# Ranking and indirect writes of a mixture of experts moved a step earlier, deeper tile loads, expert sums moved a step later

### Which function is being tuned?

```python
def moe_ff(x, w_gate, w1, b1, w2, b2):
    t = x.reshape(B * T, D)                       # 2048 x 128
    probs = jax.nn.softmax(t @ w_gate, axis=-1)   # 8 experts
    tw, ti = lax.top_k(probs, TOP_K)              # 2 of 8
    tw = tw / jnp.sum(tw, axis=-1, keepdims=True)
    out = jnp.zeros_like(t)
    for e in range(N_EXPERTS):
        we = jnp.sum(jnp.where(ti == e, tw, 0.0), axis=-1)
        h = jax.nn.gelu(t @ w1[e] + b1[e]) @ w2[e] + b2[e]   # 128 -> 512 -> 128
        out = out + we[:, None] * h
    return out.reshape(B, T, D)

h = x + attention(layer_norm(x, ln1_w, ln1_b), w_qkv, b_qkv, w_o, b_o)
return h + moe_ff(layer_norm(h, ln2_w, ln2_b), w_gate, w1, b1, w2, b2)
```

### What does the change do?

- `NX = 4` buffers for tile and weights become `NX = 6` for the X tile and `NW = 5` for the weights; `load` is split into `load_x` and `load_w`. `begin(half)` issues a half's first loads; for the second half this stands before the last three stores of the first.
- The first half's ranking (`do_rank`, `copy_totals`, `first_rows`, `sort_rows`, `name_tiles`) and its `scatter` stand one step earlier; the scatter no longer waits for the expert number of each tile.
- The gates of the last three blocks move into `drain`; the last block's output projection and two of the bias terms move ahead of the first tile. The second half's ranking stands at tiles 8 and 9 where it stood at 12 and 13.
- In the covariance layer the expert sums (`combine`) of blocks 4 to 7 move from the step before the block enters into the step in which it enters.

ScalarE's program follows TensorE's order. The core of the diff:

```diff
-NX, NY, NYG = 4, 3, 8
+NX, NW, NY, NYG = 6, 5, 3, 8
...
+        def timely(u):
+
+            return None if u and LAYERS[u[0]] == "ffn" and u[1] >= NB - 3 else u
...
-            def load(ph, at):
+            def load_x(ph, at):
 
                 half, i = divmod(at, NTL)
                 k = (ph * NAT + at) % NX
                 if i == 0:
                     sp.wait_ge(scattered[half], 16 * GROUPS * (ph + 1))
-                    need(sp, sorted_, ph, half)
                 need(sp, x_turned, ph, at - NX)
                 sp.dma_start(XT[:, k], sorted_u[half][i * P:i * P + P, :]).then_inc(x_in[k], 16)
+
+            def load_w(ph, at):
+
+                half, i = divmod(at, NTL)
+                k = (ph * NAT + at) % NW
+                if i == 0:
+                    need(sp, sorted_, ph, half)
                 e = sp.value_load(EID[0:1, half, i:i + 1], min_val=0, max_val=E - 1)
-                need(sp, hid_act, ph, at - NX)
+                need(sp, hid_act, ph, at - NW)
                 sp.dma_start(W1[:, k], d["w1b"][bass.ds(e, 1)].rearrange("o p f -> (o p) f")).then_inc(w1_in[k], 16)
 
...
-                for at in range(NX - 1):
-                    load(ph, at)
-                for at in range(NAT):
-                    if at + NX - 1 < NAT:
-                        load(ph, at + NX - 1)
-                    store(ph, at)
+                def begin(half):
+                    for i in range(NW - 1):
+                        load_w(ph, half * NTL + i)
+                    for i in range(NX - 1):
+                        load_x(ph, half * NTL + i)
+
+                begin(0)
+                for half in range(2):
+                    for i in range(NTL):
+                        at = half * NTL + i
+                        if i + NX - 1 < NTL:
+                            load_x(ph, at + NX - 1)
+                        if i + NW - 1 < NTL:
+                            load_w(ph, at + NW - 1)
+                        store(ph, at)
+                        if half == 0 and i == NTL - 1 - NY:
+                            begin(1)
...
             def step(u, t, a, m, n, p):
+                u = timely(u)
+                ranks = m and LAYERS[m[0]] == "ffn" and m[1] == NB - 1
...
-                if a and LAYERS[a[0]] == "ffn" and a[1] == NB - 1:
-                    do_rank(a[0] // 2, 0, 1)
+                if ranks:
+                    do_rank(m[0] // 2, 0, 0)
...
+                if ranks:
+                    do_rank(m[0] // 2, 0, 1)
...
+                if u:
+                    do_uT(*u)
...
-                if u:
-                    do_uT(*u)
...
+                if u:
+                    do_gate(*u)
...
-                if i == 0:
-                    do_weT(ph, 0)
                 if i == 1:
+                    do_uT(layer, NB - 3)
+                if i == 2:
+                    do_gate(layer, NB - 3)
                     do_uT(layer, NB - 2)
-                    do_onT(layer, NB - 1)
-                if i == 2:
-                    do_b2(ph, 0)
                 if i == 3:
                     do_gate(layer, NB - 2)
-                    do_wo(layer, NB - 1)
                 if i == 4:
-                    do_weT(ph, 1)
+                    do_uT(layer, NB - 1)
                 if i == 5:
-                    do_b2(ph, 1)
-                if i == 6:
-                    do_weT(ph, 2)
-                if i == 7:
-                    do_uT(layer, NB - 1)
+                    do_gate(layer, NB - 1)
                 if i == 8:
-                    do_b2(ph, 2)
+                    do_rank(ph, 1, 0)
                 if i == 9:
-                    do_gate(layer, NB - 1)
-                if i == 12:
-                    do_rank(ph, 1, 0)
-                if i == 13:
                     do_rank(ph, 1, 1)
-                if i == NTL:
-                    do_weT(ph, 3)
-                if i == NTL + 1:
-                    do_b2(ph, 3)
+                if i in (10, 12):
+                    do_weT(ph, i // 2 - 3)
+                if i in (11, 13):
+                    do_b2(ph, i // 2 - 3)
...
+                do_weT(ph, 0)
                 do_outT(layer, NB - 1)
+                do_weT(ph, 1)
+                do_b2(ph, 0)
+                do_onT(layer, NB - 1)
+                do_b2(ph, 1)
+                do_wo(layer, NB - 1)
                 turn_x(ph, 0)
                 turn_x(ph, 1)
                 hidden(ph, 0)
...
-                    if s == STEPS - DRAIN - 2:
-                        do_rank(ph, 0, 0)
...
+            def late(p):
+
+                return p and p[0] == 2 and p[1] >= HB
+
+            def step(gone, u, t, a, m, n, p, nxt):
+                u = timely(u)
+                ranks = m and LAYERS[m[0]] == "ffn" and m[1] == NB - 1
                 if a:
                     do_max(*a, 7)
-                if a and LAYERS[a[0]] == "ffn" and a[1] == NB - 1:
-                    sort_rows(a[0] // 2, 0)
                 if m:
...
+                if ranks:
+                    copy_totals(m[0] // 2, 0)
...
+                if ranks:
+                    first_rows(m[0] // 2, 0)
...
+                if ranks:
+                    sort_rows(m[0] // 2, 0)
...
-                if nxt:
-                    if nxt[0] == 2:
-                        combine(0, nxt[1])
+                if ranks:
+                    name_tiles(m[0] // 2, 0)
+                if u:
+                    do_gate(*u)
+                if block_of(u) is not None:
+                    choose(*block_of(u))
+                if late(p):
+                    combine(0, p[1])
+                    norm_in(*p)
+                if nxt and not late(nxt):
                     norm_in(*nxt)
...
-                if u:
-                    do_gate(*u)
-                if block_of(gone) is not None:
+                if block_of(gone) == (0, 0) or block_of(gone) == (1, 0):
                     weigh(*block_of(gone))
-                if block_of(u) is not None:
-                    choose(*block_of(u))
...
+                if block_of(u) == (0, 1) or block_of(u) == (1, 1):
+                    weigh(*block_of(u))
...
+            def name_tiles(ph, half):
+
                 tt(past[:], tile_no.unsqueeze(2).broadcast_to([P, NTL, E]),
                    last[:].unsqueeze(1).broadcast_to([P, NTL, E]), ALU.is_ge).then_inc(sorted_.sem, 1)
...
                 if i == 2:
-                    add_b2(ph, 0)
+                    do_gate(layer, NB - 3)
+                    choose(ph, 2)
                 if i == 3:
                     do_gate(layer, NB - 2)
-                    residual(layer, NB - 1)
-                    norm3_in(layer, NB - 1)
+                if i == 4:
+                    weigh(ph, 2)
                 if i == 5:
-                    add_b2(ph, 1)
-                if i == 8:
-                    add_b2(ph, 2)
-                if i == 9:
                     do_gate(layer, NB - 1)
                     choose(ph, 3)
-                if i == 11:
+                if i == 7:
                     weigh(ph, 3)
-                if i == 12:
+                if i == 8:
                     copy_totals(ph, 1)
-                if i == 13:
+                if i == 9:
+                    first_rows(ph, 1)
                     sort_rows(ph, 1)
-                if i == NTL + 1:
-                    add_b2(ph, 3)
+                    name_tiles(ph, 1)
+                if i in (11, 13):
+                    add_b2(ph, i // 2 - 3)
...
-                weigh(ph, 2)
+                add_b2(ph, 0)
+                add_b2(ph, 1)
+                residual(layer, NB - 1)
+                norm3_in(layer, NB - 1)
...
-                need(pool, sorted_, ph, half)
+                need(pool, sorted_, ph, half, 10)
...
-                    if s == STEPS - DRAIN - 1:
+                    if s == STEPS - DRAIN - 2:
                         scatter(ph, 0)
```

More of the change, by code:

```diff
@@ L141, in build @@
         wmean = sb("wmean", [P, 2 * H])
-        W1 = sb("W1", [P, NX, FF + FC])
+        W1 = sb("W1", [P, NW, FF + FC])
         w2 = sb("w2", [P, E * FC, D])
@@ L233, in build @@
         x_in = [sem(f"x_in{k}") for k in range(NX)]
-        w1_in = [sem(f"w1_in{k}") for k in range(NX)]
+        w1_in = [sem(f"w1_in{k}") for k in range(NW)]
         y_out = [sem(f"y_out{k}") for k in range(NY)]
@@ L680, in hidden @@
                 need(pe, x_copied, ph, at)
-                pe.wait_ge(w1_in[n % NX], 16 * (n // NX + 1))
+                pe.wait_ge(w1_in[n % NW], 16 * (n // NW + 1))
                 ring_e.take(pe, ("hid", ph, at))
                 for c in range(FC):
-                    k = mm(act_bank("hid", ph, at)[:, c * P:c * P + P], W1[:, n % NX, c * P:c * P + P],
+                    k = mm(act_bank("hid", ph, at)[:, c * P:c * P + P], W1[:, n % NW, c * P:c * P + P],
                            XTT[:, n % 2, :], start=True, stop=True)
@@ L893, in step @@
                     do_exp(*a, 3)
-                    do_exp(*a, 4)
                 if u:
@@ L897, in step @@
```

(61 more changed lines are left out.)

### What did one profiled run look like?

The page is one execution under the profiler, slowest core; times in us unless marked ns, Lnnn a source line. Parts: engine busy times, 40 slices in busy tenths (PEclk is TensorE's granted clock), DMA queues, the critical chain, the costliest instruction groups (busy, mean ns, idle before and its releaser), DMA issues.

```text
span 934.5 us, 21559 instructions
## 1 busy us (share of the span) xinstructions
PE 764.0 (82%) x7166; PEld 543.8 (58%) x7166; DVE 545.9 (58%) x1370; ACT 570.6 (61%) x1332; POOL 483.3 (52%) x906
## 2 busy tenths in 40 slices
PE   2999999999997398588777779999999929859760
PEld 1755556666654397587644445666656518758660
DVE  4799997888886022034466667878898812301312
ACT  1376768787876366356555556787878716645540
POOL 6667678657734413346344555636774361063306
PEclk9798989999999599899978888999999969989995
DMA  9200000000000355464300000000000025456642
GB/s 281 89 3 2 3 2 3 3 3 3 3 3 25 87 148 158 125 165 131 87 14 13 13 13 2 3 3 2 4 2 3 8 69 135 134 143 162 167 132 66
DMA packets 58746, 56.31 MB, mean 60 GB/s; under 512 B 7944, under 2 KB 43536, under 8 KB 58640
## 3 DMA queue, kind: packets, MB, share of 16 engines
q1 hardware_dynamic: 53536, 45.17, 17.9%
q0 software_dynamic: 4096, 8.40, 3.1%
q10 hardware_dynamic: 1008, 1.38, 0.5%
HBM read 40.10 MB, written 14.29 MB: 58 GB/s over the span
## 4 chain that ended last, share of the span: by engine, by line
PE 45%; DVE 21%; POOL 13%; DMA 10%; issue 7%; ACT 2%; SPq 1%; POOLq 0%; ACTq 0%; DVEq 0%
DVE M L1093 10%; PE bankO L447 9%; DMA XT<-sorted_u 7%; PE bankE L466 7%; POOL sorted_u L1558 6%; PE bankE L420 6%; PE bankE L684 5%; PE bankR L697 4%; POOL Yg L1574 3%; DVE QKV L1055 2%; PE bankR L433 2%; PE bankE L457 2%; PE bankR L535 1%; PE bankR L487 1%; DMA Yg<-sorted_y,SLOT 1%
## 5 line engine op out<-in xcount | busy, mean ns | idle before, releaser
L1093 DVE TENSOR_REDUCE M<-bankR 128x2 f32<-128x512 f32 x512 | 326.4, 684 | 66.1 <-PE bankR L433 64.2
L832 ACT ACTIVATE Pr<-bankE 128x512 f32<-128x512 f32 x512 | 277.4, 595 | 140.9 <-PE bankE L420 138.3
L433 PE MATMUL bankR<-KQ 32*128 32x256 f32 x1024 | 172.9, 342 | 24.7 <-DVE M L1093 22.7
L447 PE MATMUL bankO<-Pr,Vx 128*32 128x256 f32 x2048 | 168.9, 403 | 0.6 <-ACT OT L826 0.3
L1291 DVE COPY Yb<-bankR 128x128 f32<-128x128 f32 x92 | 26.8, 291 | 228.2 <-PE bankR L697 224.3
L420 PEld LDWEIGHTS bankE<-KQ 32*128 32x128 f32 x1024 | 79.4, 189 | 100.9 <-issue 65.1
L420 PE MATMUL bankE<-KQ 32*128 32x256 f32 x1024 | 133.0, 337 | 3.0 <-DMA KQ<-MT 3.0
L433 PEld LDWEIGHTS bankR<-KQ 32*128 32x128 f32 x1024 | 110.9, 193 | 36.3 <-DVE M L1093 31.7
L944 ACT ACTIVATE G<-bankE,W 128x128 f32<-128x128 f32 x368 | 105.3, 370 | 42.4 <-PE bankE L684 41.3
L697 PE MATMUL bankR<-w,G 128*128 x736 | 102.1, 283 | 4.7 <-ACT G L944 2.8
L1574 POOL DMA_INDIRECT Yg<-sorted_y,SLOT x64 | 61.7, 965 | 84.8 <-DMA sorted_y<-Yb 58.5
(11 more groups left out here) (169 smaller groups left out, 1172.5 us busy)
## 6 DMA issues: line engine op xcount, KB each, us to landing
W<-in_w1b SPq DMA_DIRECT2D x92, 258.0 KB
XT<-sorted_u SPq DMA_DIRECT2D x92, 64.0 KB, 2.4
sorted_y<-Yb SPq DMA_DIRECT2D x92, 64.0 KB
sorted_u<-Yg SPq DMA_DIRECT2D x2, 1472.0 KB, 9.7
KQ<-MT SPq DMA_DIRECT2D x128, 4.0 KB
X<-in_x SPq DMA_DIRECT2D x8, 128.0 KB, 7.2
sorted_u<-U,SLOT POOLq DMA_INDIRECT x64, 2.2
Yg<-sorted_y,SLOT POOLq DMA_INDIRECT x64, 2.7
```

The lines of the kernel that those rows point to most:

```text
L433: k = mm(dve_bank("raw", layer, b, h)[:, z * T:z * T + T], QT[rows, kb, g, z * P:z * P + P], KT[rows, kb, g, :], start=True, stop=True)
L447: k = mm(bankO[SL * j:SL * j + SL, cols], Vx[:, b % VB, kc, HG * g + j, :], Pr[:, g % 2, j, kc, :], start=(g % 2 == 0 and kc == 0), stop=( ...
L832: nc.scalar.activation(Pr[:, (h // HG) % 2, h % HG], act_bank("S", layer, b, h).rearrange("p (k q) -> p k q", k=TT), ACT.Exp, scale=EXP_SC ...
L1093: v.tensor_reduce(M[:, b % 2, :, h], dve_bank("raw", layer, b, h).rearrange("p (t k) -> p t k", t=TT), AX.X, ALU.max, negate=True).then_in ...
```

### How fast was the old version?

| quantity | value |
|---|---|
| median time of 3 runs | 940.11 us (935.4 to 941.66) |
| time of the profiled execution | 936.34 us |
| its span | 934.5 us |
| TensorE matmul busy | 764.0 us (82%) |
| VectorE busy | 545.9 us (58%) |
| ScalarE busy | 570.6 us (61%) |
| GpSimd busy | 483.3 us (52%) |
| HBM read, written | 40.10 MB, 14.29 MB |

### Faster or slower?

The edit saved 5.4% of the run time.

The changed kernel takes 886.49 us (median of 10 runs, 882.68 to 902.27) against 937.13 us (933.45 to 947.47): a ratio of 0.946, 95% interval 0.942 to 0.950. It is 50.6 us faster, where 85 us were forecast.

What follows compares the result with a forecast made beforehand. The prediction took TensorE to be waiting for data that the scatter and loads bring late. Its terms, 20 us, 14 us, about 27 us and 24 us, together 85 us, gave 855 us, 80% range 828 to 890.

Steps and rivals of the forecast that it cites:

- X tiles were latency bound: Expert stretches: loads queue behind an earlier tile's store; six X buffers remove about 27 of 34 us of waits.
- The second scatter: Between expert halves: the earlier second ranking hides this scatter behind the first half, 7 us a pass, 14 us.
- The earlier first scatter: Before each pass's first tile: scatter starts roughly 13 us earlier, 10 us off each of two idles, 20 us.
- The later expert sums: Covariance layer: sums a step later take a step from 24 to 18 us, four times, 24 us.
- The rival: Blocked queue and ranking in a VectorE-bound attention step give everything back, GpSimd loop unchanged: 950 us; slower given 0.03.

### Why the prediction had the direction right and the size too large

The change made the kernel 50.6 us faster (937.13 to 886.49 us), and the main cause is the deeper loads: with the buffers back at four, and all else as changed, the kernel took 916.14 us, 29.7 us more, and TensorE waited 47.3 us for X tiles instead of 12.5. The forecast was 855 us within 828 to 890, so the time lies inside the range, near its slow end, 31.5 us above the likeliest case.

- **X tiles were latency bound: right.** (An X tile is the 128 sorted token rows that an expert's tile loads.) The prediction said that a tile's load stands behind an earlier tile's store, only about one tile ahead of its use. With four buffers the chain that ends last shows it: evacuation, store, X load, and 3.31 us later the transpose. The prediction took 27 us off the 34 us of waits between tiles; all 34 went, and putting the four buffers back cost 29.7 us.
- **The second scatter (the indirect writes that sort the second half's rows) would hide behind the first half, 7 us a pass: its mechanism did not come.** The waits before the second half's first tile are 5.87 and 6.62 us after the change, 6.67 and 6.53 before it. The scatter does start earlier, at 343.8 us where it started at 363.6, but its 16 writes take 20 us and the first half ends earlier too: the last write is issued at 362.95 us, when TensorE is on the last two tiles. Then the X loads stand in the queue behind four weight loads: these are issued from 365.19 us on, the first X load at 368.97, and TensorE turns the tile at 371.84. Another order of these loads was not tried. What the prediction booked under this term and the loads together, 41 us, came to 37.6 us in the traces, from faster tiles and a gap that moved without closing.
- **The earlier first scatter, 20 us: a size too large.** The prediction took 10 us off the idle before the first tile of each pass. With the ranking and the first scatter alone put back, the kernel took 900.94 us, so the part is worth 14.5 us. The idle of 15.9 us before the first tile did go, though the first write started only 9.7 us earlier (283.06 us for 292.78) where 13 were forecast. What the prediction left out is that attention itself got longer: in the profiled execution TensorE's granted clock was 0.50 for 12 us of the step that took in the ranking, and attention ended 6.9 us later than before. With the ranking put back that stretch ran at 1.00 and attention ended 1.5 us later than before, so 5.4 us of it go with the ranking in this execution. It is not a fixed price: the kernel with only GpSimd's norm and gather exchanged, the same program up to there, had a clock of 0.94 between 280 and 288 us and wrote its first rows at 278.33 us and turned its first tile at 303.49, 14.4 and 12.6 us ahead of the kernel before.
- **The later expert sums, 24 us: the step that failed.** The prediction named GpSimd's loop of stacking, gathers and norm as what remains, and put a covariance step at 18 us; it measured 22.85. Stacking (7.0 us), gathers (5.0) and norm (4.0) make 16 us, so 18 leaves out most of the wait in the loop, 6.8 us in which TensorE, at a clock of 0.80, and VectorE project the norm that GpSimd has just made. This could be read before the change: there the same loop, with a wait of 8.0 us, already made the 24 us of the step. So taking the sums out gave little: 6.5 us over the layer in the traces, and with the sums alone put back the layer took 147.6 us against 140.3 to 142.4 with them later; the total time, 892.87 us, does not show it clear of noise. That the loop was the bound is shown by turning one order on GpSimd, the norm before the gather: the step fell to 17.55 us, the granted clock rose to 1.00 and the kernel took 855.59 us.

That the time fell inside the range does not bear out this term. In the traces 55.4 of the 85 us came: 17.5 us of the shortfall lie in the sums, 8.7 us in the attention with the first scatter (11.3 us won of 20) and 3.4 us in the expert stretches. The other 4.8 us lie between the profiled pair and the medians (55.4 against 50.6). The rival, that the queue and the ranking give all of it back, did not come, though both its costs are in the traces: 6 us before each second half, and the half clock in the ranking's step.

### What carries over to other kernels?

When a wait is to be taken off the engine that shows it, first add up the loop that goes through the other engines, with every wait for another engine in it, before the gain is booked: here TensorE showed 20.4 us of waits for VectorE in the covariance layer, and a loop through GpSimd let the step fall from 24 to 22.85 us only. In such a loop, work that nothing in the same round needs (the gather for the next block) belongs after the work that the loop needs, where it fills a wait. And for a load that takes 2 to 3 us, of which its size makes little, count in tiles how far ahead of its use it is issued and which store it queues behind: the deeper buffers were worth more (29.7 us) than either move of work in this change (14.5 us, and 5 to 7 us in the traces), and as much as the one order on GpSimd that the change left as it was (30.9 us).

### What did the runs show of the hardware?

TensorE's clock is part of the price of a move. In the four traces with the first half's early ranking, whose programs up to the first tile differ in buffer counts at most, the granted clock between 280 and 288 us was 0.50, 0.75, 0.85 and 0.94, and the first X tile was turned between 303.5 and 310.5 us; with the ranking put back, and in the kernel before, the clock there was 1.00. The two ends of that spread, 0.50 with 310.54 us and 0.94 with 303.49 us, belong to the same program up to there, so 7 us separate two executions of it. Their windows, the changed kernel and then the one with GpSimd's norm first:

```profile
280.00:288.00 8.00, 6.27 (x54) 3.58 (x52) 5.21 (x13) 3.66 (x7) 4.03 (x4) 0.50 0.07 26
```

```profile
280.00:288.00 8.00, 7.66 (x96) 3.77 (x88) 7.36 (x18) 6.22 (x13) 6.17 (x7) 0.94 0.18 61
```

What lets the clock fall in some executions and not in others stays open; the step was not run with the ranking and without the waits around it. In the covariance step the clock and the waits went together, and which led is not shown: 0.80 in a step that ended with TensorE waiting 2.19 us for the norm, and 1.00 with a wait under 1 us, with the same 168 matmuls taking 20.26 us and 16.35 us.
